# Graph layer on 50,000 nodes: the edge attention terms move from a stage of their own into the dense stage

## Chip, cores and metric

One Trainium2 chip, and one of its cores. The metric is the device time of one launch in microseconds (us), the median of several runs. A profiled execution gives, besides, a trace of every instruction. TensorE is PE in the rows, VectorE DVE, ScalarE ACT, GpSimd POOL, SyncE SP.

## What is computed

A layer with two attention convolutions (8 heads of 64, then 1 head of 256) and one message-passing MLP over N = 50,000 nodes of D = 256 features, with E = 12,500 edges sorted by destination. Only the first attention bears on the change. Cut to that:

```python
h = (x - mu) / jnp.sqrt(var + LN_EPS) * ln_w + ln_b          # layer norm of every node
# _gat_conv, heads = 8, out_ch = 64; src, dst with self loops
h = (h @ W1).reshape(n, heads, out_ch)
a_src = jnp.sum(h * att_src[None], axis=-1)                  # attention terms of a node
a_dst = jnp.sum(h * att_dst[None], axis=-1)
e = jax.nn.leaky_relu(a_src[src] + a_dst[dst], NEG_SLOPE)
m = jax.ops.segment_max(e, dst, num_segments=n)
p = jnp.exp(e - m[dst]);  denom = jax.ops.segment_sum(p, dst, num_segments=n)
alpha = p / denom[dst]                                       # one share per edge and head
out = jax.ops.segment_sum(h[src] * alpha[..., None], dst, num_segments=n) + bias
```

The terms are linear in the normalised row, so the kernel folds W1 and the attention vectors into one matrix `a1n` of 256 x 16 (8 source and 8 destination terms), made in `prepare`.

## The kernel before

The work stands in stages, one after another, with a barrier of all engines between two: `prepare` (weights and edge tables), `gat1_scores`, `gat1_softmax`, `dense`, `gat1_messages`, and then the stages of the second attention and of the MLP for nodes that have edges.

- **`gat1_scores`** walks over T = 98 tiles of 128 edges. For each, GpSimd gathers the source and the destination rows of x (L575), VectorE takes statistics (L598, L604), GpSimd the inverse root (L587), VectorE normalises (L613), TensorE turns the four 128 x 128 squares (L630) and multiplies them by `a1n` in plain float32 (L641), ScalarE copies both out of PSUM (L655, L661), and SyncE stores the gathered destination rows (L670, for a later stage) and the turned rows (L677, read by `gat1_messages`). The terms stay in SBUF as `terms1`, with edges on partitions.
- **`gat1_softmax`** adds the terms and applies the leaky relu (L786, L790), has TensorE turn the result so that tiles lie on partitions (L825), copies it (L794), and then runs scans along the sorted edges (L728 and on).
- **`dense`** walks over all nodes, as if none had an edge, in 98 groups of 512 rows (the last has 336): layer norm, first attention layer with one's own row only, second layer, norm, MLP, norm. Each engine has its own hand-written order of stages, given to `each_group` as pairs of a lag and a stage: `(3, norm_y)` means that in its turn c the engine does `norm_y` of group c - 3. All but a few turns at either end are a hardware loop over four groups. Engines meet through semaphores alone; each executes strictly in its written order. On TensorE a turn is `turn_x` (L1263, eight transposes), `gat1(2)`, `mlp_out(1)`, `mlp_hidden(1)`, `gat1(1)`, `mlp_out(0)`, `gat1(0)`, `mlp_hidden(0)`, `gat1(3)`, `turn_x1` (L1263), `gat2(1)`, `gat2(0)`. Products of high and low parts are in a rounded float type (L1284 to L1286 of 512 columns, L1316 to L1318 of 256). Two PSUM banks each serve turning, the attention's hidden part, the node sums and the MLP's hidden part (`hid_bank`).
- On ScalarE the places that matter are `hi_of_x(1)` and `hi_of_x(0)` (L1366), which read what `turn_x` made, with `norm_s` (L1383 on `dense_v`, four of them) between; and `copy_h2(1)` (L1357), which waits until VectorE has made `dense_y` (L1545). On VectorE: `lo_of_x` (L1511), on which `gat1(1)` of the same group waits; `x_sums` and `v_sums` (L1475), `elu_of(0)` (L1531), `lo_of_hidden(0)` (L1555), `make_s` (L1585). On GpSimd: `rstd_of` (L1442, L1445), `elu_lo_of` (L1455), `add_beta` (L1464). On SyncE: the load of x (L1234) and the stores of x1, out and h2 (L1242, L1246, L1238).

Of the kernel before, what the change touches and what calls it, by code (L numbers as in the profile page):

```python
# [28 lines left out]
ALU = mybir.AluOpType  # L29
ACT = mybir.ActivationFunctionType  # L30
# [6 lines left out]
P = 128  # L37
# [96 lines left out]
def build(nc, x, src, dst, edge_attr, ln_w, ln_b, g_w1, att_src1, att_dst1, g_b1, g_w2, att_src2,  # L134
# [14 lines left out]
    with ctx:  # L149
# [8 lines left out]
        k.ends_dram = nc.dram_tensor("ends_dram", [T, P, 2 * P], F32).ap()  # L158
        k.fix_dram = nc.dram_tensor("fix_dram", [T, P, D], F32).ap()
# [36 lines left out]
        k.p1 = sb("p1", [P, T, H])  # L196
        k.ps1 = sb("ps1", [P, T, H])
# [5 lines left out]
        with ExitStack() as inner:  # L203
            k.terms1 = inner.enter_context(nc.sbuf_tensor("terms1", [P, T, 2, 2 * H], F32))
            gat1_scores(nc, k, x)
            gat1_softmax(nc, k)
        dense(nc, k, x, out)
        gat1_messages(nc, k)
# [328 lines left out]
def gat1_scores(nc, k, x):  # L537


    H, D, KC, T = k.H, k.D, k.KC, k.T  # L540
    PER = 6

    ctx, sb, sem = phase(nc, "gat1_scores")
    with ctx:
        rows_in, ones_set = sem("rows_in", PER), sem("ones_set")
        sums_set, ve_set, rstd_set = sem("sums_set"), sem("ve_set"), sem("rstd_set")
        normed, turned, ht_set, ht_out, own_out = (
            sem("normed"), sem("turned"), sem("ht_set"), sem("ht_out", PER), sem("own_out", PER))
        prods, terms_set = sem("prods"), sem("terms_set")

        rows = [sb(f"rows{s}", [P, 2, D]) for s in range(PER)]
        xn = [sb(f"xn{s}", [P, 2, D + 1]) for s in range(3)]
        ht = [sb(f"ht{s}", [P, 2, KC, P]) for s in range(PER)]
        sums = [sb(f"sums{s}", [P, 6]) for s in range(PER)]
        ve, rstd = ([sb(f"{n}{s}", [P, 2, 2]) for s in range(3)] for n in ("ve", "rstd"))
        turn_ps = k.psum[0:2]
        prod_ps = k.psum[2:4]
        block = ctx.enter_context(nc.Block())

        def pair(item):  # L560
            return Item(item.i, item.c // 2, PER // 2)

        @block.gpsimd
        def _(pool):
            for t in xn:
                last = pool.memset(t[:, :, D:D + 1], 1.0)
            last.then_inc(ones_set[0], 1)

            def gather(item):
                s = item.slot(PER)  # L570
# [191 lines left out]
def gat1_softmax(nc, k):  # L762

    H, T = k.H, k.T
    HB = 4
# [1425 lines left out]
```

## Time and profile before

| | |
|---|---|
| Time, three runs | 3789.22, 3789.25, 3792.5 us; median 3789.25 |
| The profiled execution | own time 3796.16 us, span of the trace 3794.4 us |
| Busy share of the span | PE 85%, DVE 78%, ACT 56%, POOL 62% |
| Mean granted TensorE clock | 0.907 of full |
| DMA | 446.84 MB, mean 118 GB/s |

The busy shares are means over stages that are unlike each other: some keep TensorE at its full clock without a gap, some run at half the clock (1.2 of 2.4 GHz), and the softmax hardly uses it. So the stages have to be read apart, by the windows that they fill in the trace. The chain that the page follows back from the last instruction covers only the last 40 us or so and says nothing of the stages at issue.

### The profile page before, as it was taken

Reading aid. Unit: us, or ns where it says so; the run is one execution under the profiler, and the core shown is the slowest. Engines: PE = TensorE matmul, PEld = TensorE weight load, DVE = VectorE, ACT = ScalarE, POOL = GpSimd, SP = SyncE. Lnnn points to the kernel's source line nnn. Section 1 sums busy time; section 2 is a strip of 40 time slices with the busy share of each in tenths; the row PEclk is TensorE's granted clock in tenths of the full one; section 3 lists DMA queues with packets and bytes.
Section 4 is the critical chain, followed back from the end, with each engine's and each line's share of the span. In section 5 each row is a group of like instructions: output and inputs, shape, how many; then the busy total and the mean of one; then the engine's idle time right before and its main releaser. Section 6 shows DMA issues by size and latency. Waiting matters only on the chain. (4 is left out here: it accounts for less than half of the span.)

```text
span 3794.4 us, 68429 instructions
## 1 busy us (share of the span) xinstructions
PE 3208.7 (85%) x18847; PEld 2804.3 (74%) x18847; DVE 2944.2 (78%) x6079; ACT 2133.3 (56%) x4318; POOL 2351.5 (62%) x2379
## 2 busy tenths in 40 slices
PE   0788389999999999999999999699999910666987
PEld 0677379889999899998899989688888800335775
DVE  3444668888888888888888888787877745885887
ACT  0122167777777777777777777455555500664554
POOL 0888146666666666666666666466666664676886
PEclk8555589999999999999999999899999955998999
DMA  1666122322223322233222232234444322674443
GB/s 53 199 208 208 59 75 104 111 109 106 101 104 111 111 105 105 99 111 111 106 108 100 106 111 103 85 102 115 117 119 120 115 87 64 212 225 126 149 151 101
DMA packets 277644, 446.84 MB, mean 118 GB/s; under 512 B 32986, under 2 KB 192749, under 8 KB 277562
## 3 DMA queue, kind: packets, MB, share of 16 engines
q1 hardware_dynamic: 244634, 363.56, 28.8%
q0 software_dynamic: 32928, 82.38, 7.0%
q8 instruction: 28, 0.46, 0.1%
q14 instruction: 54, 0.44, 0.0%
HBM read 196.98 MB, written 256.41 MB: 119 GB/s over the span
## 5 line engine op out<-in xcount | busy, mean ns | idle before, releaser
L1455 POOL TENSOR_TENSOR dense_elu_lo<-dense_elu,dense_elu_hi 128x512 fp32r<-128x512 f32 x392 | 517.4, 1331 | 395.3 <-ACT dense_elu_hi L1413 395.3
L1318 PE MATMUL bank<-w_part,dense_elu_lo 128*128 128x256 f32 x1568 | 441.6, 282 | 0.0
L1317 PE MATMUL bank<-w_part,dense_elu_hi 128*128 128x256 f32 x1568 | 441.3, 281 | 0.0
L1316 PE MATMUL bank<-w_part,dense_elu_hi 128*128 128x256 f32 x1568 | 441.2, 281 | 0.0
L1445 POOL TENSOR_TENSOR dense_ve_rstd_shift<-dense_ve_rstd_shift,minus_half 128x4 f32<-128x4 f32 x392 | 400.1, 1021 | 32.6
L1531 DVE SCALAR_TENSOR_TENSOR dense_elu<-dense_elu,bank 128x512 f32<-128x512 f32 x392 | 266.3, 679 | 138.7 <-ACT dense_elu L1402 138.7
L1284 PE MATMUL bank<-dense_xt_hi,w1n_part 128*128 128x512 f32 x784 | 321.0, 409 | 6.4 <-DVE dense_xt_lo L1511 4.5
L1285 PE MATMUL bank<-dense_xt_lo,w1n_part 128*128 128x512 f32 x784 | 310.5, 396 | 0.0
L1286 PE MATMUL bank<-dense_xt_hi,w1n_part 128*128 128x512 f32 x784 | 310.1, 395 | 0.0
L1413 ACT ACTIVATE dense_elu_hi<-dense_elu 128x512 fp32r<-128x512 f32 x392 | 245.8, 628 | 110.8 <-DVE dense_elu L1531 110.8
L1317 PEld LDWEIGHTS bank<-w_part,dense_elu_hi 128*128 128x128 f32 x1568 | 296.0, 189 | 8.8
L1318 PEld LDWEIGHTS bank<-w_part,dense_elu_lo 128*128 128x128 f32 x1568 | 297.2, 190 | 0.0
L1316 PEld LDWEIGHTS bank<-w_part,dense_elu_hi 128*128 128x128 f32 x1568 | 296.8, 189 | 0.0
L1442 POOL TENSOR_SCALAR dense_ve_rstd_shift<-dense_sums 128x4 f32<-128x4 f32 x392 | 77.9, 199 | 335.8 <-DVE dense_sums L1475 320.4
L1357 ACT ACTIVATE dense_h<-bank 128x512 f32<-128x512 f32 x196 | 116.3, 594 | 290.4 <-DVE dense_y L1545 290.4
L1402 ACT ACTIVATE dense_elu<-bank,minus_one 128x512 f32<-128x512 f32 x392 | 253.9, 672 | 11.0 <-PE bank L1286 10.9
L1475 DVE BATCH_NORM_STATS2 dense_sums<-dense_v 128x6 f32<-128x512 f32 x392 | 257.9, 700 | 0.3
L1318 PE MATMUL bank<-mw_part,dense_hid_lo 128*128 128x256 f32 x784 | 221.7, 283 | 0.0
L1316 PE MATMUL bank<-mw_part,dense_hid_hi 128*128 128x256 f32 x784 | 220.5, 281 | 0.0
L1317 PE MATMUL bank<-mw_part,dense_hid_hi 128*128 128x256 f32 x784 | 220.2, 281 | 0.0
L1464 POOL TENSOR_TENSOR dense_x1b<-dense_y,beta 128x1024 f32<-128x1024 f32 x98 | 216.2, 2206 | 0.0
L1383 ACT ACTIVATE dense_v<-dense_v,dense_ve_rstd_shift 128x256 f32<-128x256 f32 x392 | 202.9, 591 | 12.7 <-DVE dense_ve_rstd_shift L1482 12.7
(327 smaller groups left out, 10592.3 us busy)
## 6 DMA issues: line engine op xcount, KB each, us to landing
dense_x<-in_x SPq DMA_DIRECT2D x97, 512.0 KB, 4.1
h_dram<-dense_h SPq DMA_DIRECT2D x97, 512.0 KB, 2.9
x_dram<-dense_y SPq DMA_DIRECT2D x97, 512.0 KB, 3.2
out<-dense_v SPq DMA_DIRECT2D x97, 512.0 KB, 2.6
ht_dram<-gat_scores_ht SPq DMA_DIRECT2D x98, 256.0 KB, 2.3
gat_messages_ht<-ht_dram SPq DMA_DIRECT2D x98, 256.0 KB, 2.9
x_own_dram<-gat_scores_rows SPq DMA_DIRECT2D x98, 128.0 KB, 2.8
ends_dram<-gat_messages_ends SPq DMA_DIRECT2D x98, 128.0 KB, 1.7
```

The source lines that it names most:

```text
L1284: pe.matmul(to, w[0][:, c, ch], chunk(hi[:, c, :, :]), start=(c == 0), stop=False)
L1285: pe.matmul(to, w[0][:, c, ch], chunk(lo[:, c, :, :]), start=False, stop=False)
L1286: last = pe.matmul(to, w[1][:, c, ch], chunk(hi[:, c, :, :]), start=False, stop=(c == KC - 1))
L1316: pe.matmul(part, hi[:, m, 2 * q + r, :], w[0][:, m, 0:D], start=False, stop=False)
L1317: pe.matmul(part, hi[:, m, 2 * q + r, :], w[1][:, m, 0:D], start=False, stop=False)
L1318: last = pe.matmul(part, lo[:, m, 2 * q + r, :], w[0][:, m, 0:D], start=False, stop=(r == 1 and m == chunks - 1))
L1402: act.activation(elu[item.slot(2)][:, m, :, 0:p], bank_cols(h_bank[m % 2], p), ACT.Exp, bias=k.minus_one[:, 0:1])\
L1413: act.activation(elu_hi[item.slot(2)][:, m, :, 0:p], elu[item.slot(2)][:, m, :, 0:p], ACT.Copy)\
L1445: pool.tensor_tensor(rstd[n][s][0:p, :], ve[n][s][0:p, :], k.half[0:p, :], ALU.pow)\
L1455: pool.tensor_tensor(elu_lo[s][:, m, :, 0:p], elu[s][:, m, :, 0:p], elu_hi[s][:, m, :, 0:p].bitcast(F32), ALU.subtract)\
L1475: last = dve.bn_stats(sums[n][s][0:p, q, :], two(t, q, p).rearrange("p r d -> p d r"))
L1531: dve.scalar_tensor_tensor(e, e, 1.0, bank_cols(h_bank[m % 2], p), ALU.min, ALU.max)\
```

## The change

The stage `gat1_scores` is gone. Its work is done inside `dense`, one tile of edges beside each of the 98 groups, and the order of the stages is now `prepare`, `dense`, `gat1_softmax`, `gat1_messages`. What `dense` did before stays in its order on every engine; the new stages are put between.

- GpSimd: two gathers (`gather_ends`) and one inverse root (`rstd_of_ends`) in each turn. Its turns are no longer a loop, but written out (`each_group_unrolled`), since a gather needs its column of indices known.
- VectorE: `ends_sums_of`, `ends_variance`, `ends_shift_of`. ScalarE: `norm_ends` (this took VectorE before), `copy_ends`, `copy_terms`. SyncE: three stores.
- TensorE: four transposes (`turn_ends`) and two float32 products (`terms_of_ends`), now with `a1n` as the stationary operand of 16 columns and the turned edges, 256 columns, moving. Both write the bank `hid_bank[0]`, which `mlp_hidden(0)` of the same turn takes afterwards.
- The terms go to DRAM (`terms_dram`). `gat1_softmax` reads them back with tiles on partitions, 98 x 16 KB, and so needs neither the 16 transposes nor the copies.

```diff
-            gat1_scores(nc, k, x)
-            gat1_softmax(nc, k)
         dense(nc, k, x, out)
+        gat1_softmax(nc, k)
...
+            dve.wait_ge(terms_in[0], 16)
             for j in range(2):
...
+                last = dve.tensor_tensor(scores[:, j, :, :], terms[:, 0:H, j, :], terms[:, H:2 * H, 1, :], ALU.add)
...
-            dve.wait_ge(raw_turned[0], 1)
...
+            sp.dma_start(terms[:, :, :, :].rearrange("t n j e -> t (n j e)"),
+                         k.terms_dram[:, :, :].rearrange("t n e -> t (n e)")).then_inc(terms_in[0], 16)
...
+            each_group(sp, (0, load), (4, store_x1), (1, store_own), (1, store_turned), (1, store_terms),
+                           (7, store_out), (3, store_h2))
...
+            def turn_ends(item, p):
+                pe.wait_ge(ends_normed.at(item), ends_normed.count(item))
+                after(pe, hid_lo_set[0], item, -4)
...
+                for j in range(2):
+                    for c in range(KC):
+                        last = pe.transpose(hid_bank[0][:, (j * KC + c) * P:(j * KC + c + 1) * P],
+                                            edge_ends[item.slot(4)][:, j, 1 + c * P:1 + (c + 1) * P], k.ident[:, :])
+                last.then_inc(ends_turned.at(item), 1)
+
+            def terms_of_ends(item, p):
+                pe.wait_ge(ends_copied.at(item), ends_copied.count(item))
+                for c in range(KC):
+                    last = pe.matmul(hid_bank[0][0:2 * H, 0:2 * P], k.a1n[:, c, :], ends_t[item.slot(2)][:, :, c, :],
+                                     start=(c == 0), stop=(c == KC - 1))
+                last.then_inc(terms_ps.at(item), 1)
...
+            def norm_ends(item, p):
+                e = item.slot(4)
+                act.wait_ge(ends_shift_set.at(item), ends_shift_set.count(item))
+                act.wait_ge(own_out.at(item), own_out.count(item, 16))
...
+            each_group_unrolled(pool, (0, rstd_of("x")), (1, rstd_of_ends), (2, elu_lo_of(1)), (6, rstd_of("v")),
+                                      (2, elu_lo_of(0)), (3, rstd_of("y")), (0, gather_ends), (6, rstd_of("s")),
+                                      (2, elu_lo_of(2)), (2, elu_lo_of(3)), (4, add_beta))
...
+                            (2, elu_of(1)), (5, lo_of_hidden(1)), (6, make_v(0)), (0, x_sums),
+                            (6, v_sums), (1, ends_sums_of), (2, elu_of(0)), (1, ends_variance), (7, shift_of("s")),
+                            (6, gain), (4, lo_of_x1(0)), (5, lo_of_hidden(0)), (1, ends_shift_of), (2, elu_of(3)),
+                            (0, shift_of("x")))
```

**TensorE at the start of a turn of the loop in `dense`.** Before, `turn_x` is followed at once by `gat1(2)` and `mlp_out(1)`:

```order
L1263 MATMUL bank<-ident,dense_xn 128x128 x8
L1284 MATMUL bank<-dense_xt_hi,w1n_part 128x512
L1285 MATMUL bank<-dense_xt_lo,w1n_part 128x512
L1286 MATMUL bank<-dense_xt_hi,w1n_part 128x512
L1284 MATMUL bank<-dense_xt_hi,w1n_part 128x512
L1285 MATMUL bank<-dense_xt_lo,w1n_part 128x512
L1286 MATMUL bank<-dense_xt_hi,w1n_part 128x512
L1311 MATMUL bank<-row_bias,ones 128x512
```

Now, at the same place (`dense_edge_ends` are the normalised rows of the edges' ends, `dense_ends_t` the same turned):

```order
L1143 MATMUL bank<-ident,dense_xn 128x128 x8
L1236 MATMUL bank<-ident,dense_edge_ends 128x128 x4
L1164 MATMUL bank<-dense_xt_hi,w1n_part 128x512
L1165 MATMUL bank<-dense_xt_lo,w1n_part 128x512
L1166 MATMUL bank<-dense_xt_hi,w1n_part 128x512
L1164 MATMUL bank<-dense_xt_hi,w1n_part 128x512
L1165 MATMUL bank<-dense_xt_lo,w1n_part 128x512
L1166 MATMUL bank<-dense_xt_hi,w1n_part 128x512
L1243 MATMUL bank<-dense_ends_t,a1n 16x256 x2
L1194 MATMUL bank<-row_bias,ones 128x512
```

Four transposes have come behind `turn_x`, and two products behind `gat1(2)`; nothing else changed places.

**ScalarE in the middle of a turn**, from `elu_hi_of(1)` to `exp_of(2)`. Before:

```order
L1413 ACTIVATE dense_elu_hi<-dense_elu 128x512
L1357 ACTIVATE dense_h<-bank 128x512
L1413 ACTIVATE dense_elu_hi<-dense_elu 128x512
L1366 ACTIVATE dense_xt_hi<-bank 128x512
L1383 ACTIVATE dense_v<-dense_v,dense_ve_rstd_shift 128x256 x4
L1366 ACTIVATE dense_xt_hi<-bank 128x512
L1402 ACTIVATE dense_elu<-bank,minus_one 128x512
```

Now:

```order
L1314 ACTIVATE dense_elu_hi<-dense_elu 128x512
L1332 ACTIVATE dense_edge_ends<-dense_edge_ends,dense_ends_shift,dense_ends_rstd 128x256 x2
L1258 ACTIVATE dense_h<-bank 128x512
L1314 ACTIVATE dense_elu_hi<-dense_elu 128x512
L1341 ACTIVATE dense_ends_t<-bank 128x512
L1267 ACTIVATE dense_xt_hi<-bank 128x512
L1284 ACTIVATE dense_v<-dense_v,dense_ve_rstd_shift 128x256 x4
L1348 ACTIVATE dense_edge_terms<-bank 16x256
L1267 ACTIVATE dense_xt_hi<-bank 128x512
L1303 ACTIVATE dense_elu<-bank,minus_one 128x512
```

The two norms stand ahead of `copy_h2(1)` (the first copy to `dense_h`), the copy of the turned edges ahead of the first `hi_of_x`, and the copy of the terms between the two.

## Rows read from the trace of the kernel before

**Rows 1.** Windows: busy us and instructions per engine, PEclk, DMA share, GB/s

```profile
520.00:2380.00 1860.00, 1858.43 (x12093) 1674.78 (x12092) 1637.47 (x3093) 1375.21 (x2639) 1155.79 (x1219) 1.00 0.29 105
```

**Rows 2.** Timeline: start us, us, engine, line; first instructions of three stages

```profile
88.74 0.17 POOL L566 MEMSET gat_scores_xn<- 128x2 f32 x3 [85.01 <-POOLq L225]
...
413.91 2.88 DVE L786 TENSOR_TENSOR gat_softmax_raw<-terms 128x784 f32<-128x784 f32 x2 [10.21 <-PEq L225]
...
479.29 0.14 POOL L1434 MEMSET dense_xn<- 128x4 f32 x2 [77.01 <-POOLq L225]
```

**Rows 3.** Waits from 1000 to 1199 us: total us, times, longest

```profile
POOL dense_elu_lo L1455 <- ACT dense_elu_hi L1413: 40.0, 20, 2.8
```

**Rows 4.** Timeline of PE: start of a turn, and the next turn

```profile
1214.26 1.04 PE L1263 MATMUL bank<-ident,dense_xn 128*128 128x128 f32 x8
1215.06 0.47 PE L1284 MATMUL bank<-dense_xt_hi,w1n_part 128*128 128x512 f32 x1
1215.37 0.40 PE L1285 MATMUL bank<-dense_xt_lo,w1n_part 128*128 128x512 f32 x1
1215.60 0.39 PE L1286 MATMUL bank<-dense_xt_hi,w1n_part 128*128 128x512 f32 x1
...
1219.60 0.40 PE L1284 MATMUL bank<-dense_xt_hi,w1n_part 128*128 128x512 f32 x1
...
1233.88 1.04 PE L1263 MATMUL bank<-ident,dense_xn 128*128 128x128 f32 x8
```

**Rows 5.** Timeline of PE in the last stage: plain float32 products

```profile
3500.92 1.89 PE L2022 MATMUL bank<-gine_zt,mw 128*128 128x256 f32 x8
3502.65 0.59 PE L1988 MATMUL bank<-gine_x_src,gine_ends 128*128 128x256 f32 x2
```

**Rows 6.** Window around it: columns as in Rows 1

```profile
3500.00:3506.00 6.00, 5.37 (x28) 4.43 (x27) 5.24 (x14) 3.00 (x8) 4.98 (x6) 1.00 0.50 158
```

**Rows 7.** Timeline of ACT in the same turn; in brackets the idle time ahead

```profile
1213.93 0.60 ACT L1357 ACTIVATE dense_h<-bank 128x512 f32<-128x512 f32 x1 [3.02 <-DVE dense_y L1545]
...
1215.34 0.60 ACT L1366 ACTIVATE dense_xt_hi<-bank 128x512 fp32r<-128x512 f32 x1 [0.29 <-PE bank L1263]
1215.83 2.07 ACT L1383 ACTIVATE dense_v<-dense_v,dense_ve_rstd_shift 128x256 f32<-128x256 f32 x4
1217.81 0.57 ACT L1366 ACTIVATE dense_xt_hi<-bank 128x512 fp32r<-128x512 f32 x1
```

**Rows 8.** Timeline of DVE, same turn and the next

```profile
1213.77 1.67 DVE L1585 SCALAR_TENSOR_TENSOR dense_v<-dense_v,dense_ve_rstd_shift,dense_x1b 128x256 f32<-128x256 f32 x4
...
1218.41 0.69 DVE L1511 TENSOR_TENSOR dense_xt_lo<-bank,dense_xt_hi 128x512 fp32r<-128x512 f32 x1 [0.41 <-ACT dense_xt_hi L1366]
...
1224.73 1.32 DVE L1475 BATCH_NORM_STATS2 dense_sums<-dense_x 128x6 f32<-128x512 f32 x2
...
1233.53 2.72 DVE L1585 SCALAR_TENSOR_TENSOR dense_v<-dense_v,dense_ve_rstd_shift,dense_x1b 128x256 f32<-128x256 f32 x4
```

**Rows 9.** Timeline of POOL: a gather of the old stage, and the inverse root

```profile
137.41 1.01 POOL L575 DMA_INDIRECT gat_scores_rows<-in_x,dst_idx  x1 [0.30 <-issue]
138.45 1.23 POOL L587 TENSOR_TENSOR gat_scores_rstd<-gat_scores_ve,minus_half 128x4 f32<-128x4 f32 x1
```

**Rows 10.** DMA issues: KB each, median us from issue to landing; and one issue

```profile
dense_x<-in_x SPq DMA_DIRECT2D x97, 512.0 KB, 4.1
...
x_own_dram<-gat_scores_rows SPq DMA_DIRECT2D x98, 128.0 KB, 2.8
...
1220.52 0.36 SPq L1234 DMA_DIRECT2D dense_x<-in_x  x1
```

**Rows 11.** Timeline of DVE in the softmax

```profile
424.88 2.63 DVE L728 TENSOR_TENSOR_SCAN gat_softmax_run_max<-cut_first,gat_softmax_scores 98x128 f32<-98x128 f32 x8
...
442.32 2.36 DVE L802 TENSOR_TENSOR gat_softmax_scores<-gat_softmax_scores,gat_softmax_maxima 98x1024 f32<-98x1024 f32 x2
```

**Rows 12.** Timeline: the first product of `dense`

```profile
491.81 0.80 PE L1284 MATMUL bank<-dense_xt_hi,w1n_part 128*128 128x512 f32 x1 [2.01 <-DVE dense_xt_lo L1511]
```

More of the change, by code:

```diff
@@ L1153, in dense @@
     groups = full + 1
-    assert rest * R == N - full * G and 0 < rest < P
+    assert rest * R == N - full * G and 0 < rest < P and T == groups
     ctx, sb, sem = phase(nc, "dense")
@@ L1200, in each_group, with each_group_unrolled @@
             run(engine, groups + behind, PER, (behind + 2 * PER - 1) // PER * PER, (full - 1) // PER * PER, step)
+        def each_group_unrolled(engine, *stages):
+            for c in range(groups + max(lag for lag, _ in stages)):
+                for lag, stage in stages:
+                    if 0 <= c - lag < groups:
+                        stage(Item(None, c - lag, PER), rest if c - lag == full else P)
         def after(engine, sems, item, k):
@@ L1344, in mlp_out @@
                 return stage
-            each_group(pe, (0, turn_x), (1, gat1(2)), (4, mlp_out(1)), (3, mlp_hidden(1)), (0, gat1(1)),
-                       (4, mlp_out(0)), (0, gat1(0)), (3, mlp_hidden(0)), (0, gat1(3)), (2, turn_x1), (1, gat2(1)),
-                       (1, gat2(0)))
+            def turn_ends(item, p):
+                pe.wait_ge(ends_normed.at(item), ends_normed.count(item))
+                after(pe, hid_lo_set[0], item, -4)
+                if item.i is None:
+                    after(pe, terms_set, item, -1)
+                for j in range(2):
[9 more added lines that the diff above has]
+                last.then_inc(terms_ps.at(item), 1)
+            each_group(pe, (0, turn_x), (0, turn_ends), (1, gat1(2)), (0, terms_of_ends), (4, mlp_out(1)),
+                           (3, mlp_hidden(1)), (0, gat1(1)), (4, mlp_out(0)), (0, gat1(0)), (3, mlp_hidden(0)),
+                           (0, gat1(3)), (2, turn_x1), (1, gat2(1)), (1, gat2(0)))
         @block.scalar
@@ L1428, in _ @@
-                       (0, hi_of_x(1)), (6, norm_s), (0, hi_of_x(0)), (1, exp_of(2)), (2, copy_h2(0)),
-                       (1, elu_hi_of(3)), (1, elu_hi_of(2)), (0, exp_of(1)), (3, hi_of_hidden(1)))
+                            (3, hi_of_x1(0)), (3, hi_of_x1(1)), (1, elu_hi_of(1)), (0, norm_ends), (2, copy_h2(1)),
+                            (1, elu_hi_of(0)), (0, copy_ends), (0, hi_of_x(1)), (6, norm_s), (0, copy_terms),
+                            (0, hi_of_x(0)), (1, exp_of(2)), (2, copy_h2(0)), (1, elu_hi_of(3)), (1, elu_hi_of(2)),
@@ L1431, in _ @@
+                            (0, exp_of(1)), (3, hi_of_hidden(1)))
         @block.gpsimd
         def _(pool):
-            for t in [*xn, *y]:
+            for t in [*xn, *y, *edge_ends]:
                 last = pool.memset(t[:, :, D:D + 1], 1.0)
```

249 lines of the change are left out of this document (92 added, 157 removed).

## The prediction

> **What bounds the kernel now.** I read the timeline first for where stages begin. GpSimd's first instruction of `gat1_scores` starts at 88.74 us, the first of `gat1_softmax` is at 413.91, GpSimd's first of `dense` at 479.29 [rows 2]. So the scores stage fills 413.91 - 88.74 = 325.2 us with its barrier, and the softmax 65.4 us. Stages are serial, so each is worth what it fills.
>
> Then the windows. From 520 to 2380 us `dense` keeps TensorE busy 1858.4 of 1860 us at a granted clock of 1.00, that is at its 2.4 GHz level; VectorE is busy 1637 us of it, 88%, ScalarE 74%, GpSimd 62% [rows 1]. The reader should see there that this stage belongs to TensorE and that every other engine waits for it. One turn lasts 1233.88 - 1214.26 = 19.62 us [rows 4]. Where the others have room: GpSimd waits 2.0 us at a time for `elu_hi` (40.0 us in 20 waits) in the list of waits [rows 3]; ScalarE waits 3.02 us ahead of `copy_h2(1)` [rows 7].
>
> So the change trades a serial stage of 325 us against work laid into a stage where one engine has no gap. What it costs there is first of all TensorE's own time, then whatever new wait opens on TensorE.
>
> **What it removes.** 325.2 us, whole.
>
> **TensorE's new work in a turn.** Four transposes: eight take 1215.06 - 1214.26 = 0.80 us, so four 0.40 us, and the step from transposes to products (0.31 us from L1284 to L1285, where L1285 to L1286 is 0.23) is paid once already [rows 4]. Two plain float32 products of 256 columns: the trace writes one such product as two records, and eight records of L2022, also 256 columns, take 3502.65 - 3500.92 = 1.73 us at the granted clock of 1.00 [rows 5, 6]. Four records are then 0.87 us. That they have a stationary operand of only 16 columns has no row here; I take no gain from it, since it is the 256 moving columns that L2022 shares. For one more step between kinds of product I add 0.08 us, the excess seen above. The sum is 0.40 + 0.87 + 0.08 = 1.35 us, and 98 turns make 132 us. The ends: 0.40 + 0.47 = 0.87 us a turn, if the two products ran like rounded ones (85 us), and 1.35.
>
> **What might open a wait on TensorE.** I count from T, the start of `turn_x` (1214.26). The tight path today goes through ScalarE and VectorE to `gat1(1)`: `hi_of_x(1)` starts at T + 1.1, four norms (2.0 us), `hi_of_x(0)` at T + 3.55, `lo_of_x` runs from T + 4.15 to T + 4.84 [rows 7, 8], and `gat1(1)` starts at T + 5.34 [rows 4]. Half a microsecond is left. New on this path: the 0.40 us of `turn_ends`, `copy_ends` (spacing 0.49 us, as `hi_of_x`), and `copy_terms`, 16 x 256; bounded by nothing and 0.5 us, I take 0.3. Together 1.2 us, so `lo_of_x` ends near T + 6.05. But `gat1(1)` itself now stands behind 1.35 us more of TensorE work, at T + 6.7. The path still has 0.6 us. Within it, `terms_of_ends` waits for `copy_ends`: turned at about T + 1.45, copied at T + 2.1, while TensorE is through `gat1(2)` (six products of 0.23 us, from T + 1.2) at T + 2.7: again 0.6 us. What stands behind that wait on TensorE is all of the turn, so it would be paid in full.
>
> `norm_ends` (two norms, 1.0 us) sits in ScalarE's 3.02 us of waiting, which covers it; without this cover it would push both `hi_of_x`. It is fed by a long way round: the load of x, `x_sums`, `v_sums`, `ends_sums_of` (0.66 us, half of the pair of 1.32 [rows 8]), the inverse root (at most 1.23 us [rows 9]), `ends_shift_of`, and by the store of the gathered rows (2.8 us to landing [rows 10], issued once `norm_y` is done, some 6 us earlier). Going through VectorE's order I find the shift at about T + 18.6, the norm done at T + 19.8, and `turn_ends` of the next turn at T + 21.8. Two microseconds are left. The first of two gathers is issued a good half turn ahead of `ends_sums_of`.
>
> GpSimd takes on two gathers of 1.01 us with 0.30 us ahead of each, and one inverse root, 1.0 to 1.23 us [rows 9]: 3.8 us a turn. It idles 704 of 1860 us, 7.4 us a turn [rows 1]. The root falls into the wait for `elu_hi` [rows 3]. The gathers delay `elu_lo(2)`, `elu_lo(3)` and `add_beta` by about 1.1 us, with more than 2 us before `gat2(1)`. VectorE takes on 0.66 us and two operations on 128 x 2, for which I take 0.2 us; 17.3 us of its turn become 18.1 of 21.0. Added DMA traffic is 656 KB a turn (two gathers of 128, one store of 128, one of 256, one of 16 KB) beside three stores and a load of 512 each, which lifts the DMA share from 0.29 to about 0.39 [rows 1].
>
> All of that at no cost, then: the cover is the slack of 0.6, 0.6 and 2 us.
>
> **The first turns.** Here TensorE is not the bound, and the new links are in series: the first product of `dense` stands at 491.81, 12.5 us after the start [rows 2, 12]. Now it comes behind two gathers (2.6 us of issuing), their landing, statistics and inverse root, a store of 2.8 us, two norms, four transposes, a copy and two products at half the clock. Counting through, the first turn starts some 8 us later and the second 3 us more, part of which is the turn's own 1.35. I take 10 us on top of the 98 turns, bounds 4 and 16.
>
> **The softmax.** Its lead, from 413.91 to the first scan at 424.88, is 10.97 us [rows 2, 11]. In its place: the load of 1568 KB, then two additions of 98 x 1024 (2.36 us [rows 11]) and a leaky relu over twice 1024 (as much, 2.4 us). 512 KB land in 4.1 us and 128 KB in 2.8 [rows 10], 1.3 us for 384 KB, so 1568 KB in 7.7 us; bounds 4.1 and three times 4.1. The sum is 12.5 us, that is +1.5 us, bounds -2 and +6.
>
> **Sum.** The profiled execution's own time is 3796.2 us. 3796.2 - 325.2 + 132.3 + 10 + 1.5 = 3614.8 us. This execution stands 6.9 us above the median of the three runs, so the time to expect is 3608 us, 4.8% less.
>
> **Weighed against the skill.** In the trace `make_s`, four operations with two inputs in SBUF, usually takes 1.67 us and at 1233.53 takes 2.72 us [rows 8]; a GpSimd `elu_lo` starts within it. The Trainium skill, page SBUF — State Buffer, section SBUF: two separate sides, says why that can be: VectorE and GpSimd share one pair of ports, an exclusive lock against a GpSimd operation that reads SBUF, and the loser blocks for the whole instruction. By that rule more GpSimd work, shifted against VectorE, means more such meetings. It is the second rival below.
>
> **Rivals.**
> 1. A slack of 0.6 us is used up. For it: three links (`turn_ends`, `copy_ends`, `copy_terms`) each carry a semaphore hop that I put at next to nothing, and the x load lands 1220.52 + 4.1 = 1224.62, a tenth ahead of `x_sums` [rows 8, 10], so that any slower landing reaches VectorE. Against it: TensorE's delay by its own work gives back as much as the path gains. Price: 0.1 to 0.6 us a turn, 10 to 59 us: 3618 to 3667.
> 2. VectorE becomes the bound. Every turn meets once, 1.05 us, in place of some turns. VectorE has 21.0 - 18.1 = 2.9 us a turn, of which waits for ScalarE that the order fixes take about 2; it would then exceed TensorE by up to 0.2 us, 20 us: 3628. With the late load of rival 1 on top, 3650.
> 3. The turn is cheaper than counted: the two products at the lower end, or little lost at the start. 3608 - 47 = 3561 at the least; 3590 with the start and half of it.
> 4. Slower than before. One mechanism: the load of x. SyncE issues it behind the stores, which now wait for `copy_ends` and `copy_terms`, and everything in the long way round above hangs on it. Its room is 2 us. Break-even needs (3796.2 - 3614.8) / 98 = 1.85 us a turn beyond that, so a landing of 4.1 + 3.9 = 8 us in place of 4.1. At 9 us it would be 98 us slower than before. A DMA share of 0.39 speaks against a doubling.
> 5. That the stage isn't given back can't be: nothing in `dense` waited for it, and the barrier is gone with it.
>
> **Chances.** The forecast, 3595 to 3618: 0.62. Rivals 1 and 2 together: 0.24. Rival 3: 0.11. Rival 4: 0.02, and 0.01 for a time near that of before. To hold the time 8 times in 10 the range runs from 3585 to 3660. Less than 0.2% (7.6 us) either way is about what a measurement of this kernel can't tell from no change. Faster by more 0.975, same 0.005, slower 0.02.
>
> **What the profile after would show.** `dense` begins near 89 us. In its middle TensorE is busy 99.8% or more at a clock of 1.00, and turns last 20.9 to 21.0 us; L1143 with L1236 takes 1.2 us, the four records of L1243 0.87 us. The first product comes near 8 us later after the start than before. ScalarE's wait ahead of `copy_h2(1)` shrinks from 3 to about 1 to 2 us. VectorE's wait for `hi_of_x(0)` grows to over 1 us. The softmax's scans start 12 to 13 us into the stage. I am wrong if TensorE waits in every turn at L1164 for `lo_of_x`, at L1243 for `copy_ends` or at L1236 for `norm_ends`, if its records of L1243 last otherwise, or if the loads of x land after more than 6 us.

## The result, and the profile after

| | before | after | ratio, 95% interval |
|---|---|---|---|
| Time, median (range) | 3790.88 us (3789.22 to 3794.62) | 3680.55 us (3676.64 to 3688.01) | 0.971 (0.969 to 0.973) |
| The profiled execution | own time 3796.2 us | own time 3676.6 us, span 3674.9 us | |

The change makes the kernel 2.9% faster. The forecast was 4.8% and 3608 us; the measured time is 73 us above it and 20 us above 3660 us, the upper end of the wider of its two ranges. The direction was right, the size was not. So the question is where some 60 to 70 us went.

First the starts of the stages, from the timeline after. They answer to [rows 2].

```profile
89.17 0.14 POOL L1360 MEMSET dense_xn<- 128x4 f32 x2 [85.46 <-POOLq L223]
...
2275.62 0.34 SPq L663 DMA_DIRECT2D gat_softmax_terms<-terms_dram  x1
2283.74 2.36 DVE L634 TENSOR_TENSOR gat_softmax_scores<-gat_softmax_terms 98x1024 f32<-98x1024 f32 x2 [16.56 <-DMA gat_softmax_terms<-terms_dram]
...
2288.46 0.74 DVE L575 TENSOR_TENSOR_SCAN gat_softmax_run_max<-cut_first,gat_softmax_scores 98x128 f32<-98x128 f32 x2
...
2342.87 0.36 SPq L750 DMA_DIRECT2D gat_messages_ht<-ht_dram  x1
```

`dense` starts at 89.17, where `gat1_scores` started before, so the stage is given back whole: 325.2 us. The softmax fills 2342.87 - 2275.62 = 67.3 us in place of 65.4, with the terms landed after 8.1 us (7.7 were counted) and the first scan 12.8 us in (12.5). Both terms of the sum hold. But `dense` fills 2275.62 - 89.17 = 2186.4 us. Before, it filled 2454.90 - 479.29 = 1975.6 (2454.90 is the first transfer of `gat1_messages`). That is 210.8 us more, where the forecast had 132.3 + 10 = 142.3. The whole miss is in `dense`.

The window in its middle answers to [rows 1], in the same columns:

```profile
560.00:2240.00 1680.00, 1641.85 (x10471) 1421.23 (x10469) 1413.60 (x2769) 1262.77 (x2459) 1189.37 (x1226) 1.00 0.36 126
```

TensorE is busy 97.7% and not over 99.8%: it waits 38 us in this window. The granted clock is 1.00 in the mean, so nearly all of the time is lost to waits and to work and not to the clock. Of the 93 turns from the fifth to the next to last, 59 last 21.2 to 21.5 us, and 33 last longer and end with a wait ahead of the next `turn_x` of 0.8 to 1.9 us, together 39.5 us. One more, of 22.9 us, is lengthened by the clock. It stands behind the longest of these waits, 1.93 us, and at its start the granted clock has fallen to the lower level, 0.58 in the mean of this window (columns as above):

```profile
581.50:585.30 3.80, 3.77 (x16) 3.44 (x17) 3.77 (x8) 2.56 (x5) 1.50 (x1) 0.58 0.00 0
```

That costs 1.6 us, once. One of the 33 waits, and the turn that follows it, in the timeline of PE (in brackets the idle time ahead and what ended it):

```profile
1019.89 1.06 PE L1143 MATMUL bank<-ident,dense_xn 128*128 128x128 f32 x8 [1.36 <-DVE dense_zt_lo L1465]
1020.80 0.60 PE L1236 MATMUL bank<-ident,dense_edge_ends 128*128 128x128 f32 x4
1021.15 0.48 PE L1164 MATMUL bank<-dense_xt_hi,w1n_part 128*128 128x512 f32 x1
...
1022.41 0.40 PE L1166 MATMUL bank<-dense_xt_hi,w1n_part 128*128 128x512 f32 x1
1022.74 1.04 PE L1243 MATMUL bank<-dense_ends_t,a1n 128*16 128x256 f32 x4
1023.70 0.50 PE L1194 MATMUL bank<-row_bias,ones 128*128 128x512 f32 x1
...
1041.18 1.03 PE L1143 MATMUL bank<-ident,dense_xn 128*128 128x128 f32 x8
```

The reader sees two things. `turn_x` waits 1.36 us for `dense_zt_lo`: that is `lo_of_x1(1)` of VectorE, which reads the PSUM banks that `turn_x` writes next. And from the last L1166 to L1194 it takes 1.29 us, where neighbouring products of this kind stand 0.23 to 0.24 apart [rows 4]: 1.05 us more, and L1194 itself lasts 0.50 where it lasted 0.40.

Why is VectorE late? Its timeline ahead of that wait:

```profile
1010.70 1.32 DVE L1419 BATCH_NORM_STATS2 dense_sums<-dense_x 128x6 f32<-128x512 f32 x2 [1.38 <-DMA dense_x<-in_x]
...
1014.50 2.71 DVE L1519 SCALAR_TENSOR_TENSOR dense_v<-dense_v,dense_sums,gamma 128x256 f32<-128x256 f32 x4
...
1019.07 0.68 DVE L1465 TENSOR_TENSOR dense_zt_lo<-bank,dense_zt_hi 128x512 fp32r<-128x512 f32 x1
```

One turn on, where TensorE does not wait:

```profile
1032.59 1.33 DVE L1419 BATCH_NORM_STATS2 dense_sums<-dense_x 128x6 f32<-128x512 f32 x2 [0.48 <-DMA dense_x<-in_x]
...
1036.40 1.68 DVE L1519 SCALAR_TENSOR_TENSOR dense_v<-dense_v,dense_sums,gamma 128x256 f32<-128x256 f32 x4
...
1039.92 0.70 DVE L1465 TENSOR_TENSOR dense_zt_lo<-bank,dense_zt_hi 128x512 fp32r<-128x512 f32 x1
```

In the first turn x lands 1.38 us late and `gain` (L1519) lasts 2.71 us; in the second, 0.48 and 1.68. In the second, `lo_of_x1(1)` ends at 1040.62, 0.56 us ahead of `turn_x`: with the 0.48 us of waiting for x, the room is 1.04 us. What stretched `gain` is seen on GpSimd in the same two turns:

```profile
1014.61 0.94 POOL L1407 TENSOR_TENSOR dense_ends_rstd<-dense_ends_ve,minus_half 128x2 f32<-128x2 f32 x1 [1.10 <-DVE dense_ends_ve L1542]
1015.52 1.41 POOL L1381 TENSOR_TENSOR dense_elu_lo<-dense_elu,dense_elu_hi 128x512 fp32r<-128x512 f32 x1
...
1036.51 0.94 POOL L1407 TENSOR_TENSOR dense_ends_rstd<-dense_ends_ve,minus_half 128x2 f32<-128x2 f32 x1 [1.08 <-DVE dense_ends_ve L1542]
1037.91 1.32 POOL L1381 TENSOR_TENSOR dense_elu_lo<-dense_elu,dense_elu_hi 128x512 fp32r<-128x512 f32 x1 [0.46 <-ACT dense_elu_hi L1314]
```

When VectorE is late, `dense_elu_hi` is already there, `elu_lo(1)` starts at 1015.52, in the middle of `gain` (1014.50 to 1016.2 undisturbed), and `gain` loses 1.03 us. When VectorE is on time, `elu_lo(1)` still waits 0.46 us for ScalarE and starts as `gain` ends. The Trainium skill, page SBUF — State Buffer, section SBUF: two separate sides, has the rule: a VectorE operation with two SBUF inputs and a GpSimd operation that reads SBUF exclude one another for a whole instruction. The trace agrees with it, 2.71 against 1.68 us.

Over the 93 turns this makes a step. `gain` is met by `elu_lo(1)`, that is stretched to some 2.7 us, in 33 turns, the same 33 that have the wait. The load was late by 0.84 us or more in each of them, and by 0.83 at most in the others. In these 33, lateness of x plus what `gain` lost less the wait is 1.06 us, the middle half of them within 1.05 to 1.07. A met `gain` alone (1.03) would not use the room up, and the late load alone, where it exceeds 1.06 us, would leave 6.6 of the 39.5 us. Theory A, for the experiments, is this: the two have to come together, and it is the lateness that brings the meeting.

### The profile page after: what moved, and what is told of

It reads as the page before. It is cut to its first block and busy times, and to the rows that moved or that the text cites. A ratio compares the mean times of both kernels' runs of the same rounds, so it can differ in the third digit from the quotient of the medians.

```text
span 3674.9 us, 67244 instructions
## 1 busy us (share of the span) xinstructions
PE 3117.1 (85%) x18439; PEld 2629.3 (72%) x18439; DVE 2900.6 (79%) x5977; ACT 2246.3 (61%) x4514; POOL 2408.6 (66%) x2429
## 5 line engine op out<-in xcount | busy, mean ns | idle before, releaser
L1381 POOL TENSOR_TENSOR dense_elu_lo<-dense_elu,dense_elu_hi 128x512 fp32r<-128x512 f32 x392 | 528.6, 1356 | 262.0 <-ACT dense_elu_hi L1314 261.5
L1164 PE MATMUL bank<-dense_xt_hi,w1n_part 128*128 128x512 f32 x784 | 320.6, 409 | 5.4 <-DVE dense_xt_lo L1455 5.0
L1166 PE MATMUL bank<-dense_xt_hi,w1n_part 128*128 128x512 f32 x784 | 312.1, 398 | 0.0
L1332 ACT ACTIVATE dense_edge_ends<-dense_edge_ends,dense_ends_shift,dense_ends_rstd 128x256 f32<-128x256 f32 x196 | 107.4, 595 | 215.2 <-DVE dense_ends_shift L1548 214.3
L1455 DVE TENSOR_TENSOR dense_xt_lo<-bank,dense_xt_hi 128x512 fp32r<-128x512 f32 x196 | 133.7, 682 | 110.8 <-ACT dense_xt_hi L1267 110.8
L908 POOL TENSOR_TENSOR gat_messages_msg_lo<-gat_messages_msg,gat_messages_msg_hi 128x512 fp32r<-128x512 f32 x98 | 130.9, 1336 | 130.2 <-ACT gat_messages_msg_hi L853 130.1
```

Of the source, the lines that this page charges most:

```text
L1164: pe.matmul(to, w[0][:, c, ch], chunk(hi[:, c, :, :]), start=(c == 0), stop=False)
L1166: last = pe.matmul(to, w[1][:, c, ch], chunk(hi[:, c, :, :]), start=False, stop=(c == KC - 1))
L1381: pool.tensor_tensor(elu_lo[s][:, m, :, 0:p], elu[s][:, m, :, 0:p], elu_hi[s][:, m, :, 0:p].bitcast(F32), ALU.subtract)\
```

## Experiments

Each ratio below is to the kernel before on the same chip (medians there 3796.45, 3795.61 and 3800.07 us for the three groups of runs), so times are compared by ratios; 0.001 is 3.8 us. The kernel with the change has 0.971. "Sum of waits" is over the same 93 turns.

**1. The load of x ahead in SyncE's order.**

```diff
-each_group(sp, (0, load), (4, store_x1), (1, store_own), (1, store_turned), (1, store_terms),
-               (7, store_out), (3, store_h2))
+each_group(sp, (5, store_x1), (2, store_own), (2, store_turned), (0, load), (2, store_terms),
+               (8, store_out), (4, store_h2))
```

> Changed on the kernel with the change: SyncE issues the load of x between the store of the turned rows and the store of the terms, instead of behind out and h2. Theory A (two things late on VectorE must meet: the load of x reaches x_sums late, 67 us in 93 turns, and where it is later than about 0.83 us, gain is caught by an elu_lo of GpSimd and takes 2.70 in place of 1.67 us; only both together use up a room of 1.06 us ahead of lo_of_x1(1), on which turn_x waits): the wait for the load goes to under 5 us, gain takes 1.67 us in all but a few turns, the 39.5 us of waits ahead of turn_x go to under 3, and turns take 21.26 us. Time 3680.6 - 39 = 3642 (3637 to 3648). Theory B (VectorE is simply full: lateness has another source, of which the load is one): the waits shrink by less than half, 3660 or more. Theory C (TensorE's own turn is what I mis-sized and waits do not matter): no change, 3675 to 3682.

Measured: 3630.2 us, ratio 0.957 (0.955 to 0.959). No wait for x, no wait ahead of `turn_x`, `gain` met in none of the 93 turns, turns of 21.25 us. The window:

```profile
560.00:2100.00 1540.00, 1540.00 (x9858) 1337.02 (x9857) 1316.38 (x2609) 1197.98 (x2321) 1117.75 (x1160) 1.00 0.38 131
```

TensorE is busy all of the time. By spans the gain is 3674.9 - 3627.5 = 47 us, by ratios 0.0143 x 3796 = 54; more than the 39 expected, as a turn's mean fell from 21.76 to 21.25. A wait costs more than the idle time that its row shows: the 33 turns, less their waits, still last 21.41 us and not 21.25, and the one with the low clock comes on top. The load sets off the waits. That `gain` is its companion and not its own cause follows too, since only SyncE's order was touched.

**2. The store of the terms last.**

```diff
-(1, store_turned), (1, store_terms), (7, store_out), (3, store_h2))
+(1, store_turned), (7, store_out), (3, store_h2), (1, store_terms))
```

> Changed on the kernel with the change: SyncE's order alone, the store of the terms behind out and h2; the load of x keeps its place behind h2. This asks whether the lateness of the load comes from SyncE's queue (out issued 1.04 us after it is ready, since the store of the terms waits in front of it) or from the traffic (gathers beside the load). Queue: out is issued 0.1 us after norm_s, the load 0.8 us earlier than now, the wait ahead of x_sums falls from a mean of 0.72 us to under 0.2, no collision in gain, 3642 (3637 to 3650). Traffic: h2 and the load are issued when they are now, because h2 waits for copy_h2(0) and not for out, the wait for the load stays above 50 us in sum, and the time above 3665.

Measured: 3722.8 us, ratio 0.980 (0.977 to 0.982), slower than with the change. The signs of the traffic side came (over 50 us of waiting for x, a time above 3665), but neither side had named a loss. The store of the terms now stands between the store of h2 and the next load, so the load goes out later and not earlier: x is late by 92.8 us in sum, `gain` is met in 71 turns, the waits ahead of `turn_x` are 80.4 us. I had overlooked that the order is a ring. What stands is that the store of h2, which waits for ScalarE, and not out, holds the load (out goes out 0.8 us earlier here, h2 when it did), and that a load a little later costs more than its own lateness, since more turns pass the step. The room is again 1.06 us.

**3. VectorE does `lo_of_x1(1)` earlier.**

```diff
-each_group(dve, (5, lo_of_x1(1)), (4, make_y(1)), ...
-    (1, ends_shift_of), (2, elu_of(3)), (0, shift_of("x")))
+each_group(dve, (4, make_y(1)), ...
+    (1, ends_shift_of), (4, lo_of_x1(1)), (2, elu_of(3)), (0, shift_of("x")))
```

> Changed on the kernel with the change: VectorE does lo_of_x1(1) ahead of elu_of(3) and shift_of x, 0.67 us earlier in its order. It leaves the late load and the collision alone and gives the wait of turn_x 0.67 us more room. Theory A: 33 turns wait 0.67 us less, 39.5 - 20 = 19.8 us of waits stay, all in the turns with the late load; 3660 to 3663, provided elu_of(3) can be 0.6 us later (gat1(1) waits for it, some 4 us on). Rival: the wait of turn_x is not tied to lo_of_x1(1) (the releaser that the trace names is only the last of several), then no change, 3680.

Measured: 3667.3 us, ratio 0.967 (0.965 to 0.969), 16 us less than with the change. The room, worked out as above, is 1.73 us in the median in place of 1.06: 0.67 us more, as moved. The waits are 30.2 us and not 19.8, since TensorE's shorter turns leave the load less time (some 77 us late in sum) and `gain` is met in 47 turns. That `turn_x` waits for this operation is shown.

**4. `ends_variance` behind `gain`.**

```diff
-(1, ends_variance), (7, shift_of("s")), (6, gain), (4, lo_of_x1(0)),
+(7, shift_of("s")), (6, gain), (1, ends_variance), (4, lo_of_x1(0)),
```

> Changed on the kernel with the change: VectorE does ends_variance behind gain instead of ahead of it, so that GpSimd's inverse root of the ends, and elu_lo(1) behind it, start after gain and not within it. The load stays as late as it is. Theory A: gain takes 1.67 us in all turns, the wait for the load stays above 55 us in sum, but only what exceeds the room of 1.06 us reaches turn_x: 5 to 8 us in place of 39.5; 3648 (3642 to 3655). Rival D (lateness of the load alone makes the waits and the slow gain is only a companion): waits ahead of turn_x stay above 30 us and the time above 3672. Rival E (the meeting is moved, not removed: elu_lo, now later, meets make_s, 1.05 us each time, the sum stays): gain is clean, make_s slow in a third of the turns, 3670 or more.

Measured: 3703.0 us, ratio 0.976 (0.974 to 0.978): slower than with the change. `gain` is clean in all 93 turns, as intended, but my time was wrong by some 50 us. VectorE and GpSimd show the reason:

```profile
1029.49 0.94 DVE L1548 SCALAR_TENSOR_TENSOR dense_ends_shift<-dense_ends_sums,dense_ends_rstd 128x2 f32<-128x2 f32 x1
```

```profile
1029.13 1.28 POOL L1381 TENSOR_TENSOR dense_elu_lo<-dense_elu,dense_elu_hi 128x512 fp32r<-128x512 f32 x1
```

`elu_lo(1)` now meets `ends_shift_of`, an operation on 128 x 2 that with the change took 0.14 us at 1018.33 and 0.17 at 1039.18, and here takes 0.94, a mean of 0.95 over the stage. That is rival E with another victim, and in every turn: the room falls by 0.80 us, from 1.06 to 0.26, and what is left of the load's lateness goes through. 53.2 us of waits in 75 turns. So the meeting, and not only the load, carries weight: the same late load costs 39.5 us where it is met in a third of the turns and 53.2 where it is met in all.

**5 and 6. The price of the products**, on the version of experiment 1. Run 5 leaves out one of the two products and run 6 both, so their terms are not the layer's.

```diff
-for c in range(KC):     # terms_of_ends, start=(c == 0), stop=(c == KC - 1)
+for c in range(1):      # run 5: start=True, stop=True; run 6: terms_of_ends left out
```

> On the version with the load of x ahead (turn 21.25 us, no wait on TensorE, 3630 us against 3796 for the kernel before on that chip): terms_of_ends makes one of its two products, over the first 128 of the 256 features, so the terms are only half of their sum. If each product costs 0.43 us (1.73 us for eight records of L2022) and the rest of the 1.64 us of new TensorE work a turn is transposes and steps between kinds of product, a turn takes 20.82 us and the time falls by 42 us, a ratio to before of 0.9457. VectorE's room of 1.06 us covers that. If the products of 16 columns cost more than the row said (0.48 each, as 0.96 us for four records reads), 20.77 us and 47 us. If the price sits in the steps and not in the products, the turn falls by less than 0.3 us.

Measured: 3590.7 us, ratio 0.9465 (0.945 to 0.948), turns of 20.82 us. One product is worth 0.43 us, as L2022 said [rows 5]. What was mis-sized is the rest. Its timeline:

```profile
1005.78 0.40 PE L1166 MATMUL bank<-dense_xt_hi,w1n_part 128*128 128x512 f32 x1
1006.11 0.61 PE L1243 MATMUL bank<-dense_ends_t,a1n 128*16 128x256 f32 x2
1006.64 0.50 PE L1194 MATMUL bank<-row_bias,ones 128*128 128x512 f32 x1
```

0.33 us from L1166 to L1243 in place of 0.24, 0.53 for the two records of 0.43, and 0.50 for L1194 in place of 0.40: three times 0.1 us, whether one product stands there or two. The step in and out of plain float32 costs 0.3 us, and I had put 0.08.

> On the version with the load ahead: terms_of_ends left out whole; copy_terms copies the turned rows as they stand, so the terms are not the terms. TensorE keeps the four transposes. It asks for two prices: that of both products with both steps between kinds of product (1.16 us by the trace of after: 0.96 for the four records and 0.10 more for each neighbour), and where VectorE becomes the bound, which had 1.06 us of room at a turn of 21.26. TensorE alone would allow 21.25 - 1.16 = 20.09 us; VectorE alone allows 21.26 - 1.06 = 20.20. Theory A: turns of 20.2 us with waits of about 0.1 us ahead of turn_x for lo_of_x1(1), time 103 us below the version with the load ahead, ratio 0.930. If VectorE's turn is not as fixed as that (some of its waits shrink with TensorE's turn), 20.09 us, no wait, 114 us below, ratio 0.927.

Measured: 3556.3 us, ratio 0.937 (0.935 to 0.938), turns of 20.49 us. Both sides of the expectation missed: the turn fell by 0.76 us and not by 1.05 or more. The wait that appears is not that of `turn_x` but the one that the prediction watched, ahead of `gat1(1)`:

```profile
1031.25 0.50 PE L1164 MATMUL bank<-dense_xt_hi,w1n_part 128*128 128x512 f32 x1 [0.20 <-DVE dense_xt_lo L1447]
```

```profile
1030.50 0.69 DVE L1447 TENSOR_TENSOR dense_xt_lo<-bank,dense_xt_hi 128x512 fp32r<-128x512 f32 x1 [1.34 <-ACT dense_xt_hi L1260]
```

So the path through `turn_ends`, `copy_ends`, `hi_of_x` and `lo_of_x` is as tight as the prediction drew it and becomes the bound once TensorE's products are gone. It was the right path to look at; it was not the only one.

**7. The operands swapped back**, on the version of experiment 1: the turned edges stationary, `a1n` moving.

```diff
-last = pe.matmul(hid_bank[0][0:2 * H, 0:2 * P], k.a1n[:, c, :], ends_t[item.slot(2)][:, :, c, :], ...)
+for j in range(2):
+    for c in range(KC):
+        last = pe.matmul(hid_bank[0][:, j * 2 * H:(j + 1) * 2 * H], ends_t[item.slot(2)][:, j, c, :],
+                         k.a1n[:, c, :], ...)
```

> On the version with the load ahead: the operands of terms_of_ends as in the old stage, the turned edges stationary (128 x 128, four times) and a1n moving, 16 columns; the terms are stored with edges on partitions (128 rows of 128 bytes) and the softmax adds them with strides. It undoes the swap of operands that came with the change. The old stage's eight records took 1.73 us at the granted clock of 0.50; scaled to 1.00 that is 0.87 us in place of the 0.96 us of now: the turn falls by 0.1 us, 9 us in all, less some us that the strided additions cost in the softmax; ratio 0.955. Rival: loading 128 x 128 float32 weights four times doesn't scale or isn't hidden at the full clock, and the turn becomes longer, by up to 0.8 us (78 us, ratio 0.977).

Measured: 3611.05 us, ratio 0.952 (0.950 to 0.953): the fastest kernel with nothing left out, 1.9% of the time before below the change as made. Turns last 20.98 us, 0.27 less, where 0.1 was expected.

```profile
1009.92 0.39 PE L1167 MATMUL bank<-dense_xt_hi,w1n_part 128*128 128x512 f32 x1
1010.15 0.96 PE L1245 MATMUL bank<-a1n,dense_ends_t 128*128 128x16 f32 x8
1010.97 0.48 PE L1195 MATMUL bank<-row_bias,ones 128*128 128x512 f32 x1
```

The eight records start 0.23 us after their neighbour, so that the step in is gone, and take 0.82 us to the next. The 128 rows of 128 bytes cost nothing that shows. The strided additions take 3.70 us in place of 2.36, and the softmax fills 69.0 us in place of 67.4.

**8 and 9. The gathers later.** On the kernel with the change, SyncE's order untouched.

```diff
-(2, elu_lo_of(0)), (3, rstd_of("y")), (0, gather_ends), (6, rstd_of("s")),
-(2, elu_lo_of(2)), (2, elu_lo_of(3)), (4, add_beta))
+(2, elu_lo_of(0)), (3, rstd_of("y")), (6, rstd_of("s")),
+(2, elu_lo_of(2)), (2, elu_lo_of(3)), (0, gather_ends), (4, add_beta))
```

> On the kernel with the change, SyncE's order as it was: GpSimd issues the two gathers behind elu_lo(3) instead of behind the root of y, about 5 us later, after the load of x has gone out. It asks how much of the load's lateness is traffic. Of its lateness 0.84 us is the later issue (7.10 in place of 6.26 us after turn_x) and some 1.5 us a longer landing. Traffic: the load lands in about 4.1 us again, the wait ahead of x_sums falls from 67 us in sum to under 10, gain is met by no elu_lo, and the time is as with the load ahead, a ratio of 0.957 to 0.961. Rival: the gathers don't slow the load (its landing stays above 5 us), the waits stay: 0.971. Third: gathers in the way of add_beta delay make_s and with it VectorE, a new wait: above 0.975.

Measured: 3876.7 us, ratio 1.022 (1.020 to 1.023): slower than before the change. x is late by 0.2 us in all, but another wait has come. From the list of waits, 1000 to 1990 us (total us, times, longest):

```profile
PE bank L1143 <- DVE dense_zt_lo L1465: 82.9, 40, 2.5
DVE dense_ends_sums L1536 <- DMA dense_edge_ends<-in_x,dst_idx: 82.3, 41, 2.5
```

VectorE waits 2 us a turn for the gathered rows, and TensorE as long. That is no direct hand-over: VectorE is late again, so `gain` is met in 86 of the 93 turns, with x on time, and the wait plus the 1.03 us of the meeting less TensorE's wait is 1.04 us, the same room. This bears theory A out with another source of lateness. Nor do the waits account for turns of 23.75 us. At the start of 26 of the 93 turns the granted clock has fallen to its lower level, and such a turn takes some 1.5 us longer (22.98 without its wait, 21.43 in the others). Each of the 26 stands behind a wait of 2.0 to 3.6 us; some 50 waits of 2.0 to 2.4 us were followed by no fall.

With turns so long this does not yet say that the gathers slow the load. Hence run 9: the same, and the later steps of the ends one turn later on every engine, as `(2, ends_sums_of)` for `(1, ends_sums_of)`.

> On the kernel with the change, SyncE's order as it was (load of x behind h2): the gathers behind elu_lo(3) as in the run before this one, and every later step of the edges' ends one turn later on its engine, so that the gathered rows have a whole turn more to land. In the run before, the wait for the load had gone (0.2 us in sum) but x had more time there, as VectorE waited for the gathered rows 82 us in 41 turns and a turn took 23.75 us. Here the traffic theory is tested without that wait. Traffic (the gathers beside the load make it land late): the wait ahead of x_sums stays under 10 us in sum at turns of 21.25 us, gain is clean, no wait ahead of turn_x; ratio 0.956 to 0.960. Rival (the load was only on time because turns were long): the waits ahead of x_sums come back, over 40 us in sum, ratio 0.967 to 0.973. Second rival: the gathers late push add_beta and through make_s VectorE: 0.975 or more.

Measured: 3644.8 us, ratio 0.959 (0.958 to 0.961). x late by 0.2 us in all, `gain` never met, TensorE busy 1538.97 of 1540 us from 560 to 2100; turns of 21.39. The 0.14 us over run 1 lie ahead of `turn_x`, which starts 0.12 us later behind its neighbour; `elu_lo(1)` meets `ends_shift_of` here in 83 of the 93 turns, 0.92 us in the mean, as in run 4. The load, from its issue on SyncE to its use on VectorE, with the change and then in run 9:

```profile
1027.02 0.35 SPq L1093 DMA_DIRECT2D dense_x<-in_x  x1
...
1032.59 1.33 DVE L1419 BATCH_NORM_STATS2 dense_sums<-dense_x 128x6 f32<-128x512 f32 x2 [0.48 <-DMA dense_x<-in_x]
```

```profile
1025.76 0.35 SPq L1093 DMA_DIRECT2D dense_x<-in_x  x1
...
1030.73 1.32 DVE L1419 BATCH_NORM_STATS2 dense_sums<-dense_x 128x6 f32<-128x512 f32 x2
```

In run 9 `turn_x` starts at 1018.59, so the load goes out 7.2 us behind it, near the 7.1 of the change, and has landed 5.0 us later at most, where it took 5.6. Traffic it is. From the DMA issues, 1000 to 2000 us (times, KB each, median us to landing), with the change:

```profile
h_dram<-dense_h SPq DMA_DIRECT2D x46, 512.0 KB, 4.3
...
dense_edge_ends<-in_x,src_idx POOLq DMA_INDIRECT x46, 4.7
dense_edge_ends<-in_x,dst_idx POOLq DMA_INDIRECT x46, 6.1
```

and in run 9:

```profile
h_dram<-dense_h SPq DMA_DIRECT2D x47, 512.0 KB, 3.2
...
dense_edge_ends<-in_x,src_idx POOLq DMA_INDIRECT x47, 2.9
dense_edge_ends<-in_x,dst_idx POOLq DMA_INDIRECT x47, 3.9
```

With the gathers beside them the store of h2 lands 1.1 us later, and the gathers themselves 1.8 and 2.2 us later.

**10. The cheaper products without the load ahead.** Experiment 7 with SyncE's order as in the change.

> The swapped operands of terms_of_ends (0.27 us a turn less on TensorE, 19 us in all with the load ahead), but the load of x left behind h2 as in the kernel with the change. It asks what the cheaper product is worth while VectorE's lateness is there. A turn of TensorE alone is 20.98 us, and the room ahead of lo_of_x1(1) falls from 1.06 to 0.79 us. Theory A: in turns where the load is late and gain is met, the turn's length is VectorE's and the 0.27 us come to nothing; the other 60 turns give them. Gain 16 us, a ratio of 0.966 to 0.968, and waits ahead of turn_x of about 48 us (39.5 + 33 x 0.27). If the waits had nothing to do with the room, the whole 26 us, 0.964.

Measured: 3674.7 us, ratio 0.967 (0.965 to 0.968), and 53.5 us of waits. The time is as expected, the reasoning behind it was off. I expected 33 of 93 turns to give none of the 0.27 us; the swap is worth 0.0044 of the time before (17 us) here and 0.0050 (19 us) with the load ahead, that is nearly the same. The room stayed at 1.07 us and did not fall to 0.79. VectorE comes to `x_sums` 11.9 us after `turn_x` and not 12.2, so it moved up with TensorE; the reason that I see, not tested by itself, is that the products stand ahead of results of TensorE that VectorE waits for. What grew instead is the number of turns past the step, from 33 to 46.

## Why the prediction was wrong, step by step

- **What bounds the kernel, and the stage given back**: right. 325.2 us were forecast; `dense` begins at 89.17.
- **The softmax**: right. +1.9 us measured, +1.5 forecast; lead 12.8 against 12.5.
- **The first turns**: right. Up to the fifth turn `dense` loses 14.8 us; 10 + 4 x 1.35 = 15.4 were counted. The first product of `gat1` stands 108.42 - 89.17 = 19.3 us in, 6.7 later than before [rows 2, 12], for 8 forecast; the waits ahead of it are in the new links in series, as counted:

```profile
103.06 1.12 PE L1236 MATMUL bank<-ident,dense_edge_ends 128*128 128x128 f32 x4 [3.36 <-ACT dense_edge_ends L1332]
104.86 1.89 PE L1243 MATMUL bank<-dense_ends_t,a1n 128*16 128x256 f32 x4 [0.69 <-ACT dense_ends_t L1341]
108.42 0.80 PE L1164 MATMUL bank<-dense_xt_hi,w1n_part 128*128 128x512 f32 x1 [1.66 <-DVE dense_xt_lo L1455]
```

- **TensorE's new work, 1.35 us**: too small, the term that was mis-sized. Clean turns last 21.25, that is 1.62 us more than [rows 4]. The products were right to the hundredth (0.43 each, run 5), the transposes 0.43 for 0.40; the "one more step between kinds of product", 0.08 us, is 0.3 (runs 5 and 7). I had read only the gap from L1284 to L1285 and not asked whether there are further ones. 0.27 x 98 = 26 us.
- **"All of that at no cost, then: the cover is the slack of 0.6, 0.6 and 2 us"**: this step failed. The path to `gat1(1)` held, with VectorE's wait for `hi_of_x(0)` at 1.04 us in the mean as forecast, and it does bind once TensorE is 0.76 us shorter (run 6). What I left out is another edge into TensorE: `turn_x` waits for `lo_of_x1(1)` of the group three back, the last reader of its banks. Its room could be read before the change, as this row of VectorE before shows:

```profile
1212.53 0.69 DVE L1521 TENSOR_TENSOR dense_zt_lo<-bank,dense_zt_hi 128x512 fp32r<-128x512 f32 x1
```

  It ends at 1213.22, and `turn_x` starts at 1214.26 [rows 4]: 1.04 us. Everything that VectorE takes on or waits for in a turn draws on these 1.04 us. The waits cost 39.5 us.
- **The load of x**: I saw that it landed 0.1 us ahead of its use and put that into rival 1, at 0.1 to 0.6 us a turn. It lands 5.6 us after its issue (1027.02 to 1032.59) and not 4.1, and goes out 0.87 us later. The later issue alone was covered, since VectorE comes later too (it is ready 12.2 us after `turn_x`; 7.1 + 4.1 = 11.2). The 1.5 us of longer landing were not, and they are the gathers' (run 9). The prediction had a DMA share of 0.39 (0.36 was measured) that "speaks against a doubling" of the landing, and it did not double; a third more was enough.
- **Rival 2, the shared ports**: the right mechanism, at the wrong place. `make_s`, where I looked, is met less often than before (a mean of 475 ns an operation in place of 543, from 600 to 2100 us), `gain` more often (583 in place of 479). And I priced rivals 1 and 2 as if added or apart. In fact a load up to 0.83 us late is covered, and past that it brings the meeting with it, at which a turn goes from no wait to one of 0.8 us. A met `gain` alone would be covered too (1.03 of 1.06 us), though no turn shows it.
- **The other signs**: `turn_x` and `turn_ends` together 1.26 us in the turn shown and 1.23 in the median (1.2 forecast), turns 21.25 (20.9 to 21.0), TensorE busy 97.7% (99.8%), records of L1243 0.96 (0.87), ScalarE ahead of `copy_h2(1)` 0.77 us (1 to 2). Of what was to show me wrong, "TensorE waits in every turn at L1164, at L1243 or at L1236" did not come: the wait came at L1143, which wasn't on the list.

In sum `dense` exceeds the forecast by 68.5 us: 39.5 of waits, 26 of TensorE's longer turns, and some 3 at the ends, nearly all of it behind the last turn. By run 1, which gave back 47 us, the first two are nearer to 47 and 18: a wait costs more than its row shows, and a turn before the change lasts 19.70 us in the mean and not the 19.62 of the one read. Against it stand 7.5 us that the stages from `gat1_messages` on last less (5.6 of them in `gat1_messages`, 607.6 before and 602.0 after). These are not explained; they are there in runs 1 and 7 too, and no run was made for them.

## What to carry to other kernels

List for the bounding engine every wait of every instruction, the buffers that it overwrites among them, and read for each how long ahead of it the releaser is done; a path with 1 us of room is as real as one with 0.6. Charge all that a change puts on the releasing engine against that room, late transfers and port meetings together, as two that are hidden alone may not be hidden at once. When a queue issues a prefetch behind stores that wait for computation, move it ahead of them first: here that was worth 1.4% of the kernel, and it removed the meetings of `gain` as well. It did not remove every meeting: in run 1 `ends_shift_of` takes 0.37 us in each turn in place of 0.15, which the room covers.

## What the runs showed of the hardware that I had not expected

- A change between rounded and plain float32 products costs about 0.1 us three times (ahead of the first, within the plain group, and in the first product behind) when the stationary operand is 16 columns wide; with the 128-column operand stationary the first of them is gone and four products of 16 moving columns take 0.82 us in place of 0.96 for two of 256 (runs 5 and 7).
- A VectorE operation on 128 x 2 with both inputs in SBUF takes 0.95 us in place of 0.15 when `elu_lo` runs beside it (run 4). `lo_of_x1(0)` with an input in PSUM, which started at 1037.98 just beside `elu_lo` at 1037.91, took its usual 0.70 us; and the inverse root of GpSimd, 0.94 us long, lay within `gain` at 1036.51 without a mark on it (1.68 us). It reads SBUF too, so by the rule of the Trainium skill named above the two should exclude one another for its whole length; the measurement decides. In the turns shown only `elu_lo`, 1.3 us long, held VectorE up.
- With two indirect transfers of 128 rows each beside it, a 512 KB store landed 1.1 us later (4.3 in place of 3.2 us, run 9), at a DMA share of only 0.36; the 512 KB load took 5.6 us where it took 5.0 at most without them (run 9) and 4.1 before the change.
- The granted clock fell to its lower level behind single waits of 1.9 to 3.6 us in a stage that otherwise keeps TensorE busy, once with the change and 26 times in run 8, and each fall cost 1.5 to 1.6 us besides the wait.
